# Three PSUM banks for the maximum pass and two for the transposed scores, in an attention kernel with relative positions

## The chip, the cores and the metric

The kernel runs on one core of one Trainium2 chip. The metric is the device time of one execution in microseconds; of several executions the median is given.

## What is computed

The reference is a transformer block with adaptive layer norm: attention with relative positions, then a routed feed-forward part. The attention part, around which the change lies, is, for 16 batches of 1024 positions with 16 heads of 16 channels (the scaling and shift of the norm are left out here):

```
scores = einsum('bihd,bjhd->bhij', Q, K) * 0.25
scores = scores + einsum('bihd,ijd->bhij', Q, rel_k[clip(j - i, -32, 32) + 32]) * 0.25
attn   = softmax(scores, axis=-1)
ctx    = einsum('bhij,bjhd->bihd', attn, V) + einsum('bhij,ijd->bihd', attn, rel_v[...])
out    = ctx @ Wo.T + b_o
```

The relative term differs from a constant only where |j - i| < 32, that is in a band ("the window") around the diagonal; outside the band it is one of two constants per query row.

## The kernel before, in words

There are three stages: `project` (norm, Q, K, V), `attend`, `ffn`. The change is in `attend` alone. It works on 64 groups, a group being one batch and 4 of its heads (`HB = 4`). For every head of a group the 1024 x 1024 scores are made twice on TensorE:

- **Rows** (`score_rows`, matmuls at L925): a tile has 128 queries on the partitions and 512 keys in the columns. Its matmul is followed by one to three small matmuls against an identity (also L925) that add the band, for tiles that hold a part of the diagonal ("heavy" tiles; the others are "light"). VectorE takes the maximum over the 512 columns (`tile_max`, L1141). It serves the next group: its row maxima must be known before that group's exponentials.
- **Columns** (`score_cols`, L939), the transposed scores: 128 keys on the partitions and 512 queries in the columns, with the maximum of each query already subtracted by extra rows of the matmul. VectorE adds the band in the tiles that hold a part of it (L1178, in place in PSUM), and ScalarE takes the exponential to SBUF (L1106). From there TensorE multiplies with the values (`values`, L950).

A group has 64 tiles of each kind (`NT = 64`), numbered t. The transposed tiles come in 16 quads of 4 heads each (`QUADS`); 10 of them touch the band (window quads: numbers 0, 2, 3, 4, 6, 7, 8, 10, 11, 12) and 6 do not (far quads: 1, 5, 9, 13, 14, 15). TensorE's order is written out by hand in `step`: columns of tile t of this group, then rows of tile t of the next group, for t from 0 to 63; after the fourth tile of quad q the `values` matmuls of quad q - 1; after tile 3 the `join` of the group before (L990), which adds the relative values to the context, whereupon ScalarE copies the context out (`context_out`, L1088); in every second group, after each even tile from 14 to 60, one slice of the band table of later groups (`table`, L898), which ScalarE copies out (L1071). These are called table groups here (31 of the 64, g = 0, 2, ..., 60); the others are plain groups. At the group's end come `relative_values` (L965 to L970) with `turn_max` in the middle, and the first tile of the next group follows.

VectorE's order is: add the band of tile t (window quads only), then the maximum of rows tile t. ScalarE's order is: exponential of tile t, then a copy of a table slice or of the context where there is one.

All in flight lies in the 8 banks of PSUM, each 128 x 512 in fp32: banks 0 and 1 hold the context of the group; banks 2 and 3 the rows tiles in turn (`S_BANKS`); banks 6, 4, 5 the transposed tiles in turn (`ST_BANKS`); bank 7 the table slices and the turned maxima (`SPARE`); banks 4 and 5 (`RELV_BANK` and the next) hold the relative values at the group's end. TensorE waits ahead of each tile for its bank, in program order:

```
if t >= 3:
    pe.wait_ge(exp_ok, t - 2)
elif t >= 1:
    pe.wait_ge(relv_free, t)
score_cols(t, b4, b3)
...
if t >= 2:
    pe.wait_ge(s_free, t - 1)
score_rows(t, n4, n3)
```

`exp_ok` counts the exponentials, so columns tile t waits for exponential t - 3; `s_free` counts the maxima, so rows tile t waits for maximum t - 2. `relv_free` is raised by ScalarE when it has copied each half of the relative values out (L1124).

Of the kernel before, what the change touches and what calls it, by code (L numbers as in the profile page):

```python
# [26 lines left out]
ALU = mybir.AluOpType  # L27
ACT = mybir.ActivationFunctionType
# [9 lines left out]
HB = 4  # L38
NG = H // HB
CH = 512  # L40
# [711 lines left out]
def attend(nc, dr, w, ngroups=B * NG):  # L752


    with ExitStack() as ctx:
# [20 lines left out]
        pp = ctx.enter_context(nc.psum_tensor("pp", [P, 8 * CH], F32))  # L776
        bank = lambda n: pp[:, n * CH:(n + 1) * CH]
        ctxT = pp[:, 0:2 * CH]
        S_BANKS, ST_BANKS, RELV_BANK, SPARE = (2, 3), (6, 4, 5), 4, 7
        EARLY_BANKS = (4, 5, 6, 7)  # L780

        q_in, k_in = w["q_in"], w["k_in"]
# [97 lines left out]
        def _(pe):  # L880
# [20 lines left out]
            def score_rows(t, b4, b3):  # L901

                if t == 0:
                    pe.wait_ge(k_in[b3], 16 * len(K_PARTS))
                    pe.sem_inc(k_in[b3], -16 * len(K_PARTS))
                h, ib, c = t // (NB * NC), t // NC % NB, t % NC
                out = bank(S_BANKS[t % 2])
                mms = []
                for j in range(2):
                    lo, hi = (c * CH, min((c + 1) * CH, (ib + 1) * P)) if j == 0 else (max(c * CH, (ib + 1) * P), (c + 1) * CH)  # L910
                    rows = (ROWS, C_ROWS)[j]
                    if lo < hi:
                        mms.append((out[:, lo - c * CH:hi - c * CH], queries(qpk[0:rows, b4], h, ib * P, ib * P + P),
                                    kpk[0:rows, b3, h * S + lo:h * S + hi]))
                if ib // 4 == c:
                    o = ib % 4 * P
                    mms.append((out[:, o:o + P], top[:, b4, h, ib, R:R + P], w["identb"][:]))
                if ib and (ib - 1) // 4 == c:
                    o = (ib - 1) % 4 * P + P - R
                    mms.append((out[0:R, o:o + R], top[:, b4, h, ib - 1, R + P:XW], w["identb"][:, P - R:P]))  # L920
                if ib < NB - 1 and (ib + 1) // 4 == c:
                    o = (ib + 1) % 4 * P
                    mms.append((out[P - R:P, o:o + R], top[:, b4, h, ib + 1, 0:R], w["identb"][:, 0:R]))
                for n, (o, l, r) in enumerate(mms):
                    mm = pe.matmul(o, l, r, start=(n == 0), stop=(n == len(mms) - 1), skip_group_check=True)  # L925
                mm.then_inc(s_full, 1)

            def score_cols(t, b4, b3):

                (jb, c), h = QUADS[t // HB], t % HB  # L930
                out = bank(ST_BANKS[t % 3])
                at = h * S + jb * P
                parts = [(far, *part) for far, lo, hi in pieces(jb, c) for part in whole_pairs(lo, hi)]
                for n, (far, lo, hi) in enumerate(parts):
                    rows = C_ROWS if far else M_ROWS
                    to = out[:, lo - c * CH:hi - c * CH]
                    if hi - lo > P:
                        to = to.rearrange("p (n o a) -> p n o a", a=P, o=2)
                    mm = pe.matmul(to, kpk[0:rows, b3, at:at + P], queries(qpk[0:rows, b4], h, lo, hi),  # L939
                                   start=(n == 0), stop=True, skip_group_check=True)  # L940
                mm.then_inc(st_win if WIN[t // HB] else st_plain, 1)
# [55 lines left out]
            pe.wait_ge(dt_ok, DF)  # L997
            pe.sem_inc(dt_ok, -DF)
            for t in range(NT):
                if t >= 2:  # L1000
                    pe.wait_ge(s_free, t - 1)
                score_rows(t, 0, 0)
            pe.wait_ge(s_free, NT)
            pe.sem_inc(s_free, -NT)
# [6 lines left out]
            def step(g, i, first, left):  # L1011
                b4, n4, b3, n3, b2 = i % Q_BUFS, (i + 1) % Q_BUFS, i % K_BUFS, (i + 1) % K_BUFS, i % 2
                tables = with_tables(i, left)
                pe.wait_ge(m_in, 32)
                pe.sem_inc(m_in, -32)  # L1015
                for t in range(NT):
                    if t >= 3:
                        pe.wait_ge(exp_ok, t - 2)
                    elif t >= 1:
                        pe.wait_ge(relv_free, t)  # L1020
                    score_cols(t, b4, b3)
                    if left >= 1:
                        if t == 0 and i % UNIT == UNIT - 1:
                            pe.wait_ge(dt_ok, DF)
                            pe.sem_inc(dt_ok, -DF)
                        if t >= 2:
                            pe.wait_ge(s_free, t - 1)
                        score_rows(t, n4, n3)

                    if t % HB == 3 and t > HB:  # L1030
                        if t // HB == 1:
                            pe.sem_inc(relv_free, -2)
                            pe.wait_ge(v_ok[b2], 1)
                            pe.sem_inc(v_ok[b2], -1)
                            pe.wait_ge(ctx_pe, 1)
                            pe.sem_inc(ctx_pe, -1)
                        values(t // HB - 1, b2)
                    if t == JOIN_AT and not first:
                        join()
                    if t in TABLE_AT and tables:  # L1040
                        table(TABLE_AT[t], (i + UNIT) % Q_BUFS)
                pe.wait_ge(exp_ok, NT)
                pe.sem_inc(exp_ok, -NT)  # L1043
                values(NQ - 1, b2)
                pe.wait_ge(pwin_ok, 1)
                pe.sem_inc(pwin_ok, -1)
                relative_values(0, R // 4, b4)
                if tables:
                    pe.wait_ge(dt_ok, DF)
                if left >= 1:  # L1050
                    pe.wait_ge(s_free, NT)
                    pe.sem_inc(s_free, -NT)
                    turn_max()
                relative_values(R // 4, R, b4)
# [7 lines left out]
        def _(act):  # L1062
# [31 lines left out]
            def step(g, i, first, left):  # L1094
                n_win = n_plain = 0
                for t in range(NT):
                    q = t // HB
                    if t % HB == 0 and q >= RING:
                        ring_free(q - RING)
                    if WIN[q]:  # L1100
                        n_win += 1
                        act.wait_ge(added, n_win)
                    else:
                        n_plain += 1
                        act.wait_ge(st_plain, n_plain)
                    act.activation(prob[:, q % RING * HB + t % HB], bank(ST_BANKS[t % 3]), ACT.Exp,  # L1106
                                   scale=SCALE).then_inc(exp_ok, 1)
                    if t in TABLE_AT and with_tables(i, left):
                        table_out(TABLE_AT[t], (i + UNIT) % Q_BUFS)
                    if t == JOIN_AT and not first:  # L1110
                        context_out()
                act.sem_inc(added, -n_win)
                act.sem_inc(st_plain, -n_plain)
                act.wait_ge(win_ok, NWIN)
                act.wait_ge(pv_ok, NQ)
                act.sem_inc(win_ok, -NWIN)
                act.sem_inc(pv_ok, -NQ)
                if left >= 2:
                    act.sem_inc(bufs_free, 1)
                half = R // 2  # L1120
                act.wait_ge(ctxs_free, 1)
                for k in range(2):
                    act.wait_ge(relv_full, k + 1)
                    act.activation(relvs[:, k * half:(k + 1) * half].rearrange("p a h i -> p (a h i)"),  # L1124
                                   bank(RELV_BANK + k), ACT.Copy).then_inc(act_step, 1)
                    act.wait_ge(act_step, k + 1)
                    act.sem_inc(relv_free, 1)
                act.sem_inc(relvs_ok, 1)
                act.sem_inc(relv_full, -2)
                act.sem_inc(act_step, -2)  # L1130
# [7 lines left out]
        def _(v):  # L1138
            def tile_max(t):
                v.wait_ge(s_full, t + 1)  # L1140
                v.tensor_reduce(tmax[:, t // NC, t % NC:t % NC + 1], bank(S_BANKS[t % 2]), AX, ALU.max).then_inc(s_free, 1)  # L1141

            def row_max():

# [23 lines left out]
            def step(g, i, first, left):  # L1168
                n_win = 0
                for t in range(NT):  # L1170
                    (jb, c), h = QUADS[t // HB], t % HB
                    if WIN[t // HB]:
                        n_win += 1
                        v.wait_ge(st_win, n_win)
                        lo, hi = window(jb, c)
                        x0 = lo - jb * P + R
                        cols = bank(ST_BANKS[t % 3])[:, lo - c * CH:hi - c * CH]
                        v.tensor_tensor(cols, cols, dt[:, i % Q_BUFS, h, jb, x0:x0 + hi - lo], ALU.add).then_inc(added, 1)  # L1178
                    if left >= 1:
                        tile_max(t)  # L1180
# [634 lines left out]
```

## Time and profile before

| | us |
|---|---|
| median of 3 runs | 6430.7 |
| lowest, highest | 6424.8, 6431.85 |
| the profiled execution, its own time | 6416.28 |
| the profiled execution, its span | 6414.5 |
| busy: TensorE matmul | 5926.0 |
| busy: VectorE | 4336.5 |
| busy: ScalarE | 3321.3 |

The span is what the trace covers. A matmul is pipelined and its end in the trace is modelled, so TensorE is counted as busy where one matmul's end covers the wait of the next: the distances between the starts of its instructions are what to read.

### The profile page before, as it was taken

The page shows a single profiled execution, that of the slowest core. Times are in us where ns is not written, and L with a number is a line of the kernel's source. Part 1 is how long each engine was busy: PE and PEld are TensorE (multiplying, and loading weights), DVE is VectorE, ACT ScalarE, POOL GpSimd, SP SyncE. Part 2 cuts the span into 40 slices and gives each one's busy share as a digit, 9 for nine tenths or more (in the row PEclk, how much of TensorE's full clock was granted, in tenths as well). Part 3 has the DMA queues.
Part 4 walks back from the last instruction along what each step waited for, and adds up shares of the span by engine and source line. Part 5 has one row for each costly group of instructions (what it writes and reads, how often), then busy time and mean ns, then how long its engine had stood idle before and what let it go on. Part 6 is the DMA issues. An engine that isn't in the chain of part 4 may idle for free. (4 is left out here: it accounts for less than half of the span.)

```text
span 6414.5 us, 164034 instructions
## 1 busy us (share of the span) xinstructions
PE 5926.0 (92%) x67980; PEld 3184.8 (50%) x67980; DVE 4336.5 (68%) x9391; ACT 3321.3 (52%) x5811; POOL 1269.9 (20%) x1297
## 2 busy tenths in 40 slices
PE   5987999999999999999999999999999999678987
PEld 2543455555455555455554545555554554345554
DVE  5675766666666766666666666766666667377885
ACT  3553555555555555555555555555555555322222
POOL 3443111111111111111111111111111111133333
PEclk8997999999999999999999999999999999889998
DMA  3455122222222222222222222222222220224443
GB/s 126 173 176 130 18 39 40 40 39 36 36 36 37 36 36 36 36 38 38 43 39 36 36 36 37 36 36 36 39 44 37 38 36 21 68 91 140 134 130 96
DMA packets 283112, 377.95 MB, mean 59 GB/s; under 512 B 131102, under 2 KB 218368, under 8 KB 269572
## 3 DMA queue, kind: packets, MB, share of 16 engines
q1 hardware_dynamic: 270084, 342.40, 24.7%
q0 software_dynamic: 12288, 25.21, 1.6%
q8 instruction: 521, 8.54, 0.6%
q14 instruction: 219, 1.79, 0.1%
HBM read 244.04 MB, written 129.62 MB: 58 GB/s over the span
## 5 line engine op out<-in xcount | busy, mean ns | idle before, releaser
L1141 DVE TENSOR_REDUCE tmax<-pp 128x1 f32<-128x512 f32 x4096 | 2775.6, 686 | 678.0 <-PE pp L925 616.9
L1106 ACT ACTIVATE prob<-pp 128x512 f32<-128x512 f32 x4096 | 2382.4, 598 | 1200.7 <-DVE pp L1178 750.0
L939 PE MATMUL pp<-qpk,kpk 98*128 98x512 bf16 (+5 forms) x6656 | 1648.2, 310 | 38.9 <-PEq L1015 20.0
L925 PE MATMUL pp<-kpk,qpk 96*128 96x512 bf16 (+7 forms) x5632 | 1601.9, 329 | 40.4 <-DVE tmax L1141 20.8
L1178 DVE TENSOR_TENSOR pp<-pp,dt 128x160 f32<-128x160 f32 (+2 forms) x2560 | 798.9, 313 | 691.2 <-PE pp L939 675.9
L1222 POOL COPY dt<-prob 128x768 f32<-128x768 f32 (+2 forms) x640 | 434.5, 679 | 4139.4 <-PE pp L950 4139.4
L950 PE MATMUL pp<-prob,vs 128*17 128x512 f32 (+3 forms) x11264 | 1082.0, 484 | 0.2 <-PEq L1043 0.2
L939 PEld LDWEIGHTS pp<-qpk,kpk 98*128 98x128 bf16 (+1 forms) x6656 | 557.0, 100 | 826.3 <-ACT prob L1106 519.6
L925 PE MATMUL pp<-identb,dt 128*32 128x32 bf16 (+1 forms) x5632 | 804.7, 202 | 2.2 <-issue 2.2
L925 PEld LDWEIGHTS pp<-kpk,qpk 96*128 96x128 bf16 (+1 forms) x5632 | 529.4, 100 | 491.6 <-DVE tmax L1141 325.2
L925 PEld LDWEIGHTS pp<-identb,dt 128*32 128x32 bf16 (+1 forms) x5632 | 446.7, 96 | 657.3 <-issue 545.3
L965 PE MATMUL pp<-dt,rvt 128*16 128x32 f32 x16384 | 524.8, 244 | 45.2 <-issue 43.9
L965 PEld LDWEIGHTS pp<-dt,rvt 128*16 128x16 f32 x16384 | 493.4, 107 | 108.4 <-issue 108.0
L968 PE MATMUL pp<-dt,rvt 128*16 128x28 f32 x4096 | 511.4, 244 | 16.0 <-issue 16.0
L970 PE MATMUL pp<-dt,rvt 128*16 128x28 f32 x4096 | 508.8, 243 | 9.5 <-issue 9.4
L898 PE MATMUL pp<-qpk,rkp 96*128 96x64 bf16 x6144 | 474.1, 233 | 34.7 <-PEq L888 34.7
L1071 ACT ACTIVATE dt<-pp 128x512 f32<-128x512 f32 (+1 forms) x768 | 440.8, 580 | 81.6 <-PE pp L898 72.8
L1124 ACT ACTIVATE ctxs<-pp 128x512 f32<-128x512 f32 x128 | 77.9, 609 | 684.1 <-PE pp L970 684.1
L898 PEld LDWEIGHTS pp<-qpk,rkp 96*128 96x128 bf16 x6144 | 367.8, 111 | 104.9 <-issue 35.4
L970 PEld LDWEIGHTS pp<-dt,rvt 128*16 128x16 f32 x4096 | 370.0, 118 | 14.9 <-issue 14.9
L968 PEld LDWEIGHTS pp<-dt,rvt 128*16 128x16 f32 x4096 | 355.1, 115 | 15.1 <-issue 15.1
L950 PEld LDWEIGHTS pp<-prob,vs 128*17 128x17 f32 x11264 | 265.8, 116 | 164.1 <-issue 142.7
(143 smaller groups left out, 4789.4 us busy)
## 6 DMA issues: line engine op xcount, KB each, us to landing
qpk<-q_parts SPq DMA_DIRECT2D x384, 128.0 KB
kpk<-k_parts SPq DMA_DIRECT2D x384, 128.0 KB, 7.1
xin<-in_L_attn_x_dram SPq DMA_DIRECT2D x32, 1024.0 KB, 5.7
rb<-recip_by_head SPq DMA_DIRECT2D x256, 128.0 KB, 2.7
q_parts<-part SPq DMA_DIRECT2D x96, 256.0 KB, 2.2
k_parts<-part SPq DMA_DIRECT2D x96, 256.0 KB, 2.3
v_by_block<-vout SPq DMA_DIRECT2D x128, 128.0 KB, 1.7
rb<-v_by_block SPq DMA_DIRECT2D x64, 256.0 KB, 7.1
```

The costliest lines, as they stand in the source:

```text
L898: mm = pe.matmul(out[:, k], w["rkp"][0:ROWS, at:at + P], q[:, a], start=True, stop=True)
L925: mm = pe.matmul(o, l, r, start=(n == 0), stop=(n == len(mms) - 1), skip_group_check=True)
L939: mm = pe.matmul(to, kpk[0:rows, b3, at:at + P], queries(qpk[0:rows, b4], h, lo, hi), start=(n == 0), stop=True, skip_group_check=True)
L950: mm = pe.matmul(ctxT[32 * h:32 * h + DK + 1, lo:hi], vs[:, b2, jb, :, far * HB + h], prob[:, q % RING * HB + h, lo - c * CH:hi - c * CH], ...
L965: pe.matmul(out[32 * q:32 * q + DK], w["rvt"][:, XW - 1 - x], win[:, :, :, x], start=True, stop=(0 < q < 3), skip_group_check=True)
L968: pe.matmul(out[0:DK, :, 1:NB], w["rvt"][:, XW - 1 - x], win[:, :, 0:NB - 1, x], start=False, stop=True, skip_group_check=True)
L970: mm = pe.matmul(out[96:96 + DK, :, 0:NB - 1], w["rvt"][:, XW - 1 - a], win[:, :, 1:NB, a], start=False, stop=True, skip_group_check=True)
L1071: act.activation(to[:, :, j0:j1, x0:x0 + XF], src[:, :, i0:i0 + j1 - j0, :], ACT.Copy).then_inc(dt_ok, 1)
L1106: act.activation(prob[:, q % RING * HB + t % HB], bank(ST_BANKS[t % 3]), ACT.Exp, scale=SCALE).then_inc(exp_ok, 1)
L1141: v.tensor_reduce(tmax[:, t // NC, t % NC:t % NC + 1], bank(S_BANKS[t % 2]), AX, ALU.max).then_inc(s_free, 1)
L1178: v.tensor_tensor(cols, cols, dt[:, i % Q_BUFS, h, jb, x0:x0 + hi - lo], ALU.add).then_inc(added, 1)
L1222: pool.tensor_copy(dt[:, b4, :, jb, x0:x0 + hi - lo], prob[:, s0:s0 + HB, lo - c * CH:hi - c * CH]).then_inc(pool_step, 1)
```

## The change

Bank 4 goes from the transposed tiles to the rows tiles. The relative values move from banks 4 and 5 to 5 and 6, and the waits follow: a columns tile waits for the exponential of the tile two before, a rows tile for the maximum of the tile three before. Nothing is computed differently and no instruction that does work is added or removed.

```
@@ attend
-        S_BANKS, ST_BANKS, RELV_BANK, SPARE = (2, 3), (6, 4, 5), 4, 7
+        S_BANKS, ST_BANKS, RELV_BANK, SPARE = (2, 3, 4), (5, 6), 5, 7
@@ score_rows, and tile_max on VectorE
-                out = bank(S_BANKS[t % 2])
+                out = bank(S_BANKS[t % 3])
@@ score_cols, and the exponential and the band's add
-                out = bank(ST_BANKS[t % 3])
+                out = bank(ST_BANKS[t % 2])
@@ TensorE, the first group's rows tiles
-                if t >= 2:
-                    pe.wait_ge(s_free, t - 1)
+                if t >= 3:
+                    pe.wait_ge(s_free, t - 2)
                 score_rows(t, 0, 0)
@@ TensorE, step
-                    if t >= 3:
-                        pe.wait_ge(exp_ok, t - 2)
-                    elif t >= 1:
-                        pe.wait_ge(relv_free, t)
+                    if t >= 2:
+                        pe.wait_ge(exp_ok, t - 1)
+                    else:
+                        pe.wait_ge(relv_free, t + 1)
                     score_cols(t, b4, b3)
                     if left >= 1:
...
-                        if t >= 2:
-                            pe.wait_ge(s_free, t - 1)
+                        if t >= 3:
+                            pe.wait_ge(s_free, t - 2)
                         score_rows(t, n4, n3)
```

## Rows read from the trace of the kernel before

**Rows 1.** The page, its first part: busy time by engine.
```profile
PE 5926.0 (92%) x67980; PEld 3184.8 (50%) x67980; DVE 4336.5 (68%) x9391; ACT 3321.3 (52%) x5811; POOL 1269.9 (20%) x1297
```
**Rows 2.** The page, groups of instructions: xcount | busy us, mean ns of one | idle before.
```profile
L1141 DVE TENSOR_REDUCE tmax<-pp 128x1 f32<-128x512 f32 x4096 | 2775.6, 686 | 678.0 <-PE pp L925 616.9
L1106 ACT ACTIVATE prob<-pp 128x512 f32<-128x512 f32 x4096 | 2382.4, 598 | 1200.7 <-DVE pp L1178 750.0
```
**Rows 3.** The waits: who waited for whom, us in total, times, longest.
```profile
PEld pp L939 <- ACT prob L1106: 519.6, 745, 1.9
PEld pp L925 <- DVE tmax L1141: 325.2, 742, 0.8
```
**Rows 4.** Windows: busy us of PE, PEld, DVE, ACT, POOL; PEclk; DMA share; GB/s.
```profile
2965.80:3046.10 80.30, 79.98 (x1101) 44.82 (x1099) 53.57 (x109) 49.86 (x91) 11.36 (x13) 0.96 0.20 33
3046.10:3116.90 70.80, 69.65 (x907) 33.43 (x906) 51.33 (x109) 39.41 (x68) 11.36 (x13) 1.00 0.24 40
3116.90:3196.50 79.60, 78.52 (x1100) 44.32 (x1099) 53.02 (x109) 49.83 (x91) 11.37 (x13) 1.00 0.21 36
...
659.50:5488.60 4829.10, 4697.85 (x62967) 2453.34 (x62965) 3298.54 (x6804) 2808.10 (x4965) 711.21 (x816) 0.99 0.22 36
```
**Rows 5.** Timeline, window quad 8 of a plain group: start us, duration us, what.
```profile
3077.84 0.60 ACT L1106 ACTIVATE prob<-pp 128x512 f32<-128x512 f32 x1 [0.87 <-DVE pp L1178]
...
3078.16 0.39 PE L939 MATMUL pp<-qpk,kpk 98*128 98x512 bf16 x1
...
3078.56 0.40 PE L925 MATMUL pp<-kpk,qpk 96*128 96x256 bf16 x2
3078.65 0.68 DVE L1141 TENSOR_REDUCE tmax<-pp 128x1 f32<-128x512 f32 x1
3078.78 0.60 ACT L1106 ACTIVATE prob<-pp 128x512 f32<-128x512 f32 x1 [0.34 <-DVE pp L1178]
...
3079.07 0.40 PE L939 MATMUL pp<-qpk,kpk 98*128 98x512 bf16 x1
...
3079.39 0.39 PE L925 MATMUL pp<-kpk,qpk 101*128 101x512 bf16 x1
```
**Rows 6.** Timeline, the far quad 9 behind it.
```profile
3081.23 1.74 ACT L1106 ACTIVATE prob<-pp 128x512 f32<-128x512 f32 x3 [0.20 <-POOLq L1225]
...
3081.91 0.39 PE L939 MATMUL pp<-qpk,kpk 98*128 98x512 bf16 x1
3082.31 0.39 PE L925 MATMUL pp<-kpk,qpk 96*128 96x512 bf16 x1
```
**Rows 7.** Timeline, quad 1 of the same group, behind the join.
```profile
3052.34 0.39 PE L939 MATMUL pp<-qpk,kpk 98*128 98x512 bf16 x1
3052.73 2.06 ACT L1106 ACTIVATE prob<-pp 128x512 f32<-128x512 f32 x4 [0.25 <-PE pp L939]
...
3053.38 0.40 PE L939 MATMUL pp<-qpk,kpk 98*128 98x512 bf16 x1
3053.62 0.38 PE L925 MATMUL pp<-kpk,qpk 101*128 101x512 bf16 x1
```
**Rows 8.** Timeline, quad 0 at the start of another plain group.
```profile
3267.73 0.60 ACT L1124 ACTIVATE ctxs<-pp 128x512 f32<-128x512 f32 x1 [4.62 <-PE pp L970]
...
3268.65 0.60 ACT L1106 ACTIVATE prob<-pp 128x512 f32<-128x512 f32 x1 [0.33 <-ACTq L1130]
...
3269.41 0.60 ACT L1106 ACTIVATE prob<-pp 128x512 f32<-128x512 f32 x1 [0.16 <-DVE pp L1178]
...
3270.02 0.39 PE L925 MATMUL pp<-kpk,qpk 101*128 101x512 bf16 x1
```
**Rows 9.** Timeline, window quad 11 of a table group.
```profile
3166.19 0.60 ACT L1106 ACTIVATE prob<-pp 128x512 f32<-128x512 f32 x1
...
3166.85 0.41 PE L939 MATMUL pp<-qpk,kpk 101*128 101x256 bf16 x2
```
**Rows 10.** Timeline, a fourth columns tile of the last group, which has no rows tiles.
```profile
5509.32 0.40 PE L939 MATMUL pp<-qpk,kpk 98*128 98x512 bf16 x1 [0.55 <-ACT prob L1106]
```

More of the change, by code:

```diff
@@ L1105, in step @@
                         act.wait_ge(st_plain, n_plain)
-                    act.activation(prob[:, q % RING * HB + t % HB], bank(ST_BANKS[t % 3]), ACT.Exp,
+                    act.activation(prob[:, q % RING * HB + t % HB], bank(ST_BANKS[t % 2]), ACT.Exp,
                                    scale=SCALE).then_inc(exp_ok, 1)
@@ L1140, in tile_max @@
                 v.wait_ge(s_full, t + 1)
-                v.tensor_reduce(tmax[:, t // NC, t % NC:t % NC + 1], bank(S_BANKS[t % 2]), AX, ALU.max).then_inc(s_free, 1)
+                v.tensor_reduce(tmax[:, t // NC, t % NC:t % NC + 1], bank(S_BANKS[t % 3]), AX, ALU.max).then_inc(s_free, 1)
             def row_max():
@@ L1176, in step @@
                         x0 = lo - jb * P + R
-                        cols = bank(ST_BANKS[t % 3])[:, lo - c * CH:hi - c * CH]
+                        cols = bank(ST_BANKS[t % 2])[:, lo - c * CH:hi - c * CH]
                         v.tensor_tensor(cols, cols, dt[:, i % Q_BUFS, h, jb, x0:x0 + hi - lo], ALU.add).then_inc(added, 1)
```

## The prediction, made before the changed kernel was run

> **What bounds the kernel now.** I read the page first, for which engine is full: TensorE, 92% busy by its matmuls, against 68% and 52% for VectorE and ScalarE [rows 1]. The groups give the two durations that matter: a maximum takes 0.686 us, an exponential 0.598 [rows 2]. The list of waits shows what TensorE waits for: columns tiles wait for exponentials, rows tiles for maxima, each some 745 times [rows 3]. Those sums can't be used as losses: they count the weight load's idle time, during which earlier matmuls still stream. So I went to windows, one group each: a plain group takes 70.8 us and a table group 79.6 with VectorE busy for 51 to 53 of them and ScalarE for 39 to 50 [rows 4]: nobody but TensorE is full, but TensorE has holes. The timeline shows where. All that follows is read from distances between starts.
>
> A rows tile that waits for nothing starts 0.24 behind its columns tile (3053.62 after 3053.38) [rows 7]. In a window quad of a plain group [rows 5] the third one starts 0.40 behind (3078.56 after 3078.16), the fourth 0.32 behind (3079.39 after 3079.07). The fourth starts 0.06 after the second maximum ends (3078.65 + 0.68 = 3079.33). That is the two-bank limit of the maximum pass at work: 0.16 + 0.08 = 0.24 lost per window quad. In a far quad the third rows tile alone is late, 0.40 instead of 0.24 [rows 6]: 0.16 lost. Then `values` keeps TensorE at work for a while, in which VectorE and ScalarE catch up; each quad starts with both idle.
>
> **The change, part by part.** Instructions are neither added nor removed, so each term is a start that moves. TensorE works in program order, so a columns tile that waits for its bank holds back the rows tile behind it and all that follows; the same goes the other way round.
>
> *1. The third bank of the maximum pass.* The waits just described end: rows tile t then needs maximum t - 3, which in [rows 5] is long past. By itself this gives 0.24 per window quad and 0.16 per far quad.
>
> *2. Two banks for the transposed tiles, window quads of plain groups.* From [rows 7] comes the price of a wait: the fourth columns tile there starts at 3053.38, and the first exponential of that quad ended one duration after 3052.73, at 3053.33, so a columns tile starts 0.05 after the exponential that frees its bank. In [rows 5] the first exponential ends at 3078.44 and the second at 3079.38. Now the third columns tile can't start before 3078.49 (it did at 3078.16), its rows tile starts at 3078.73, and 0.51 later (the distance from 3078.56 to 3079.07, a heavy tile) TensorE is ready at 3079.24 for the fourth columns tile; but that waits for the second exponential, until 3079.43. Its rows tile starts at 3079.67, not 3079.39: the quad is **0.28 us longer**, although the maximum's waits are gone. The reason is simple: the exponential and the maximum of a window tile both start behind VectorE's add of the band and end together (3079.38 and 3079.33). The wait ends at the same moment as before, but ahead of the columns tile and not ahead of the rows tile, so one columns tile's 0.24 is no longer hidden beside it. VectorE's order (add, maximum, add) sets this moment, and nothing in the change moves it. Ten such quads: +2.8 per plain group. The bounds for one: 0 if the wait did not move, and 0.33 if the shift of the third columns tile (3078.49 against 3078.16) were carried on in full.
>
> *3. Far quads of plain groups.* No add stands between matmul and exponential there. The first exponential ends at 3081.83 (3081.23 + 0.60), so the third columns tile may start at 3081.88, and it started at 3081.91 [rows 6]: it fits by 0.03. So the gain of 0.16 stays, in five of the six far quads: -0.8 per plain group. Were it late, the gain would go down to 0.
>
> *4. Quad 1, behind the join.* ScalarE copies the context before its first exponential, so the four exponentials start at 3052.73, when TensorE has three columns tiles out [rows 7]. With two banks the third columns tile, at 3052.34 now, waits for the end of the first exponential, to 3053.38. Its rows tile starts at 3053.62, and 0.5 later (a heavy tile again), at 3054.12, the fourth columns tile starts (the second exponential, in the merged row of four in 2.06, ended some 0.3 earlier). It started at 3053.38: **+0.74**, in every group but the first. The bounds are 0 and 1.04 (3053.38 against 3052.34).
>
> *5. Quad 0 and the relative values' banks.* Both transposed banks now hold relative values at the group's end. ScalarE's second copy ends at 3268.33 [rows 8]. The second columns tile waits for it and would start some 0.1 later than now; VectorE is still in the first maximum then, so this is hidden and I cost it at nothing, at most 0.3 if the release goes slowly. The first exponential ends at 3269.25, so the third columns tile starts at 3269.30, its rows tile at 3269.54, the fourth columns tile at 3270.06 (second exponential: 3270.01) and its rows tile at 3270.30, not 3270.02: the same +0.28 as in other window quads, and it is counted among the ten.
>
> *6. Table groups.* Up to tile 13 they run as plain ones: quads 0, 2 and 3 at +0.28 and quad 1 at +0.74, together +1.58. From then on a table slice lies between tiles and every wait is already past: in the tightest place the exponential of two tiles before ends at 3166.79 and the columns tile starts at 3166.85 [rows 9], 0.06 behind it, where 0.05 is enough. No gain and no loss there.
>
> *7. The last group* has no rows tiles and is a chain between columns, exponentials and `values`. TensorE stands idle there for 0.55 ahead of a fourth columns tile, until an exponential is done [rows 10], the quad's first. Now it must wait for the second, which ends one step later; four exponentials in a row took 2.06, so a step is (2.06 - 0.60) / 3 = 0.49 [rows 7]: 16 quads x 0.49 = 7.8.
>
> *8. The first group's rows tiles* are bound by VectorE at 0.686 each; a third bank changes nothing but the first few. Zero.
>
> The sum: 32 plain groups x (2.8 - 0.8 + 0.74 = 2.74) = 87.7; 31 table groups x 1.58 = 49.0; last group 7.8; less 0.7 for the first group, which has no join. Together +144. In the profiled execution that is 6416 + 144 = 6560; that execution took 14 us, 0.2%, less than the median of the runs, so against the median I say 6430.7 + 144 = **6575**, 2.2% slower.
>
> There is a rule against this sum. TensorE's holes in front of rows tiles repeat quad after quad [rows 5, 6]. The Trainium skill, "Perfetto Trace Analysis", section Optimization Strategy, says that consistent bubbles on the engine that should be full can mean too little PSUM for the next tile. By it the third bank goes where the bubble is, and the sum would be that of part 1 alone. I take the sum by rows, because they show that the bank taken away is the one that is needed next.
>
> **The rivals.**
>
> *A. The third bank pays (faster).* If the exponential of two tiles before were always done in time, part 1 alone would count: 32 x (10 x 0.24 + 5 x 0.16) = 102 and in table groups 31 x (3 x 0.24 + 0.16) = 27, so 6430.7 - 129 = **6302**. It speaks for it that the waits on maxima are as many as those on exponentials [rows 3]. Against it: the point that decides is whether the first exponential of a window quad ends before TensorE reaches the third columns tile, and it ends at 3078.44 against 3078.16 [rows 5]. The skill's rule on bubbles named above would have this outcome. Chance 0.05.
>
> *B. One wait replaces the other (little slower).* If in window quads the new wait merely took the old one's place, only the join, the far quads and the last group would count: 32 x (0.74 - 0.8) + 31 x 0.74 + 8 - 1 = 28, so **6459**. It needs a columns tile to start ahead of the exponential's end, against [rows 7]. Chance 0.10, and 0.03 more that gains and losses cancel within 0.2%.
>
> *C. The clock falls more often (slower still).* Over the attention stretch the granted clock was 0.99 of full speed [rows 4], so about 2% of 4829 us, near 100 us, went at the lower level, 1.2 GHz. A table group that began so (0.96) took 80.3 against 79.6 [rows 4], 0.7 more. If the new waits at the start of every group brought it on in all of them, some 48 more (I count 100 us as some 15 times of 7 us, an estimate), it would add 48 x 0.7 = 34, and at most half of 7 us each, 168, if nothing ran beside it. So **6609 to 6743**. The Trainium skill, "TensorE: Matmul & The Clock Gate", section A second HAM failure mode: psum-queue depth-cycling, describes a kernel whose cycling through PSUM banks left short idle times that made the clock go up and down; by that rule this rival would come true. The trace before has such holes in every plain quad and stays at 0.99, so I give it 0.15.
>
> The forecast itself has 0.67.
>
> **How the numbers follow.** A difference of 0.2% (13 us) is about what a measurement of this kernel can tell from no change. Slower by more: forecast, B and C, 0.67 + 0.10 + 0.15 = 0.92; within: 0.03; faster: 0.05. The bounds of the parts: without the far quads' gain +26 (6601); window quads at 0.33, +20; the join at 0, -47 (6528). With most of C this makes 6530 to 6650; left out are A, the cancelling, B and the end of C, near 0.2.
>
> **What the changed profile would show.** In window quads of plain groups the third columns tile starts 0.05 behind the first exponential's end and the third rows tile 0.24 behind it; the quad lasts 0.28 longer. Far quads last 0.16 less. In quad 1 the third columns tile follows the first exponential. The waits on maxima vanish from the list and those on exponentials grow in number. A plain group gets some 2.7 us longer and a table group 1.6; if both grow alike, the step on table groups is wrong. If PEclk falls, C. I am wrong altogether if the exponentials of window tiles end ahead of the maxima, or if TensorE's starts in [rows 5] do not mark its real waits.

## The result, and the profile after

| | before | changed |
|---|---|---|
| median, 4 runs each | 6429.63 us | 6549.37 us |
| lowest, highest | 6424.8, 6431.85 | 6544.56, 6558.59 |
| ratio to before | | 1.0189, 95% interval 1.0171 to 1.0207 |
| span of the profiled execution | 6414.5 | 6556.8 |

The kernel is 120 us slower in the median (110 to 133 by the interval of the ratio); 6575 was forecast, with 6530 to 6650 as the range. The two profiled executions lie further apart, 142.3 us, because that of the changed kernel was the slowest of its four and that of the kernel before was quicker than the median of its own. The trace is compared below, so its parts add up to 142 and not to 120.

The page of the changed kernel (groups of instructions: busy us, mean ns of one, then idle time before them and its releaser):

```profile
PE 5903.4 (90%) x67980; PEld 3166.1 (48%) x67980; DVE 4333.9 (66%) x9391; ACT 3337.1 (51%) x5811; POOL 1269.8 (19%) x1297
...
L1141 DVE TENSOR_REDUCE tmax<-pp 128x1 f32<-128x512 f32 x4096 | 2754.4, 686 | 743.6 <-PE pp L925 699.1
L1106 ACT ACTIVATE prob<-pp 128x512 f32<-128x512 f32 x4096 | 2399.3, 597 | 1306.3 <-DVE pp L1178 837.2
```

Every engine did the same number of instructions, at the same 686 and 597 ns [rows 2], and each has a smaller share of a longer span: nothing works longer, everybody waits longer. Whom TensorE waits for is in the list of waits:

```profile
PEld pp L939 <- ACT prob L1106: 958.7, 1562, 2.2
```

Columns tiles wait for exponentials 1562 times, against 745 [rows 3], and the line of rows tiles that wait for maxima, 742 times before, has shrunk to one wait of 0.3 us. The count doubled mainly because each window quad of plain groups, and the first three of table groups, now has two such waits (32 x 10 x 2 + 31 x 3 x 2 = 826), where it had two on maxima.

The windows, one group each and then the whole stretch of groups 0 to 62:

```profile
3101.60:3175.70 74.10, 68.98 (x907) 32.74 (x906) 51.26 (x109) 39.60 (x68) 11.34 (x13) 1.00 0.24 38
3175.70:3257.40 81.70, 78.60 (x1100) 44.47 (x1098) 53.09 (x109) 50.12 (x91) 11.36 (x13) 1.00 0.23 37
```

```profile
650.90:5617.00 4966.10, 4675.46 (x62966) 2434.01 (x62964) 3294.76 (x6803) 2822.75 (x4964) 710.75 (x816) 0.99 0.22 35
```

The plain group takes 74.1 against 70.8 and the table group 81.7 against 79.6 [rows 4]. Single groups vary, mostly at their start; the mean of 28 of either kind (groups 4 to 60), from first exponential to first exponential, went from 72.40 to 74.98 (+2.58) and from 81.26 to 83.01 (+1.75). The stretch went from 4829.1 to 4966.1 [rows 4], +137.0, at the same granted clock, 0.99. The parts of the 142: +2.5 ahead of the first group's rows tiles, -11.1 in them, +137.0, +10.3 in the last group, +3.7 behind it.

The same window quad 8 of a plain group, in the changed kernel (timeline: start us, duration us, what, idle time before it):

```profile
3135.75 0.60 ACT L1106 ACTIVATE prob<-pp 128x512 f32<-128x512 f32 x1 [1.13 <-DVE pp L1178]
...
3136.40 0.40 PE L939 MATMUL pp<-qpk,kpk 98*128 98x512 bf16 x1 [0.16 <-ACT prob L1106]
3136.57 0.68 DVE L1141 TENSOR_REDUCE tmax<-pp 128x1 f32<-128x512 f32 x1
3136.64 0.39 PE L925 MATMUL pp<-kpk,qpk 96*128 96x256 bf16 x2
3136.69 0.60 ACT L1106 ACTIVATE prob<-pp 128x512 f32<-128x512 f32 x1 [0.34 <-DVE pp L1178]
...
3137.34 0.40 PE L939 MATMUL pp<-qpk,kpk 98*128 98x512 bf16 x1
...
3137.58 0.38 PE L925 MATMUL pp<-kpk,qpk 101*128 101x512 bf16 x1
...
3138.89 0.40 PE L939 MATMUL pp<-qpk,kpk 98*128 98x512 bf16 x1
3139.13 0.38 PE L925 MATMUL pp<-kpk,qpk 96*128 96x384 bf16 x2
```

The third columns tile starts 0.05 behind the first exponential's end (3135.75 + 0.60 = 3136.35), the fourth 0.05 behind the second's (3137.29). Both rows tiles follow at 0.24: they wait for nothing now. The second maximum (3136.57 + 0.68 = 3137.25) ends beside the second exponential, as in [rows 5]. The last two lines are the first tiles of quad 9. Its columns tile starts 1.31 behind the last rows tile of quad 8, and before the change 1.32 behind it (3080.71 less 3079.39), so what quad 8 lost is not made up:

```profile
3080.71 0.40 PE L939 MATMUL pp<-qpk,kpk 98*128 98x512 bf16 x1
```

Quad 1, behind the join:

```profile
3107.91 0.40 PE L939 MATMUL pp<-qpk,kpk 98*128 98x512 bf16 x1
...
3108.79 2.41 ACT L1106 ACTIVATE prob<-pp 128x512 f32<-128x512 f32 x4 [0.28 <-ACTq L1090]
3109.44 0.40 PE L939 MATMUL pp<-qpk,kpk 98*128 98x512 bf16 x1 [0.92 <-ACT prob L1106]
...
3110.17 0.40 PE L939 MATMUL pp<-qpk,kpk 98*128 98x512 bf16 x1
```

TensorE stands idle for 0.92 ahead of the third columns tile, which starts 0.05 behind the first exponential; in [rows 7] that tile had long started and the fourth one waited. In quad 11 of the table group behind it nothing is changed:

```profile
3226.32 0.60 ACT L1106 ACTIVATE prob<-pp 128x512 f32<-128x512 f32 x1
...
3226.98 0.41 PE L939 MATMUL pp<-qpk,kpk 101*128 101x256 bf16 x2
```

The distance is 0.66 as in [rows 9]. And one place that no row ahead of the prediction shows, VectorE in the first group's rows tiles, before the change and after it:

```profile
601.85 1.29 DVE L1141 TENSOR_REDUCE tmax<-pp 128x1 f32<-128x512 f32 x2 [12.46 <-PE pp L925]
603.50 1.29 DVE L1141 TENSOR_REDUCE tmax<-pp 128x1 f32<-128x512 f32 x2 [0.36 <-PE pp L925]
605.15 1.29 DVE L1141 TENSOR_REDUCE tmax<-pp 128x1 f32<-128x512 f32 x2 [0.36 <-PE pp L925]
```

```profile
604.32 40.76 DVE L1141 TENSOR_REDUCE tmax<-pp 128x1 f32<-128x512 f32 x64 [12.31 <-PE pp L925]
```

With two banks VectorE did maxima in pairs and stood idle for 0.36 before most pairs; with three it did all 64 in one go.

### The profile page after: what moved, and what is told of

It is laid out like the page before. It is cut to its first block and busy times, and to the rows that moved or that the text cites. A ratio compares the mean times of both kernels' runs of the same rounds, so it can differ in the third digit from the quotient of the medians.

```text
span 6556.8 us, 164034 instructions
## 1 busy us (share of the span) xinstructions
PE 5903.4 (90%) x67980; PEld 3166.1 (48%) x67980; DVE 4333.9 (66%) x9391; ACT 3337.1 (51%) x5811; POOL 1269.8 (19%) x1297
## 5 line engine op out<-in xcount | busy, mean ns | idle before, releaser
L939 PEld LDWEIGHTS pp<-qpk,kpk 98*128 98x128 bf16 (+1 forms) x6656 | 535.9, 99 | 1234.0 <-ACT prob L1106 958.7
L925 PEld LDWEIGHTS pp<-kpk,qpk 96*128 96x128 bf16 (+1 forms) x5632 | 555.5, 100 | 164.3 <-issue 13.8
```

## The experiments

To see every term by itself I took the length of each quad from the trace, from its predecessor's last rows tile to its own (quad 0: from the group's first columns tile), and the median of it over 28 groups of either kind, here in us:

```
quad               0    1    2    3    4    5    6    7    8    9   10   11   12   13   14   15
plain before    2.42 6.39 3.71 3.71 3.81 3.66 3.58 3.49 3.80 3.66 3.71 3.71 3.81 3.66 3.58 3.43
plain changed   2.96 7.15 3.99 3.98 4.09 3.47 3.82 3.76 4.07 3.46 3.99 3.98 4.09 3.47 3.41 3.28
table before    2.42 6.39 3.71 3.80 4.46 4.37 4.33 4.17 4.43 4.37 4.34 4.19 4.48 4.36 4.32 3.88
table changed   2.70 7.14 3.99 4.12 4.46 4.37 4.33 4.17 4.43 4.37 4.34 4.19 4.48 4.36 4.32 3.82
```

Quad 0 varies from group to group (2.42 to 3.69 in plain groups before), as some groups begin at the lower clock; undisturbed plain groups of the changed kernel have 2.70 there. In groups 7, 19, 31 and 43 the first exponential comes some 0.3 later than in others, before the change too; only the new wait lets TensorE feel it, and quad 0 takes 2.96 to 2.98 there. Why it comes later is open. Where a quad's difference is named below, it is one of these medians.

**The wait alone, by kind of quad.** Three kernels keep all banks as before and only wait as the changed kernel does, each in one kind of quad. They compute the same as before.

```
-                    if t >= 3:
+                    if t >= 2 and (WIN[t // HB]):
+                        if t == 2:
+                            pe.wait_ge(relv_free, t)
+                        pe.wait_ge(exp_ok, t - 1)
+                    elif t >= 3:
                         pe.wait_ge(exp_ok, t - 2)
```

In window quads:

> Banks as before the change; in window quads alone a columns tile waits for the exponential of two tiles before instead of three. Theory (the lost bank costs through this wait, because the exponential ends together with the maximum and now stands ahead of the columns tile): +0.28 us in each of 10 window quads of 32 plain groups, in 3 of each of 31 table groups and about 5 us in the last group, together +120 us. Rival (the price is the join behind which ScalarE copies the context): under +20 us. Rival (the price is the placement of the banks or the clock, not a wait): 0.

Measured: 6543.38 us, ratio 1.0183 (1.0166 to 1.0200), +117 us. The window quads of plain groups are longer by 0.24 to 0.28, quads 2 and 3 of table groups by 0.28 and 0.31, and all others keep their length within 0.01 (quad 0 aside). Theory held; both rivals are out. This wait, with nothing else changed, makes as large a loss as the whole change does, in which the price of quad 1 comes on top and the third bank gives some back.

In quad 1, with `t // HB == 1` as the condition:

> Banks as before the change; the stricter wait in quad 1, behind the join, alone. Theory: +0.6 to 0.76 us in 62 groups, together +38 to +47 us. Rival (one wait takes the place of another and nothing is lost): 0. Rival (the join is nearly all of the price): over +100 us.

Measured: 6475.61 us, ratio 1.0080 (1.0063 to 1.0097), +49 us. Quad 1 is 0.73 longer in both kinds of group, and all others stay within 0.01. The 49 lies just above the 38 to 47 expected; 62 x 0.73 = 45 is inside the interval (40 to 62).

In the other far quads, with `not WIN[t // HB] and t // HB != 1`:

> Banks as before the change; the stricter wait in the five far quads that don't follow the join. Theory: the exponential is over 0.03 us before the third columns tile needs it, so only the last group is longer, +2.5 us, no difference that can be measured. Rival (a second transposed bank less costs wherever tiles are in flight): 5 x 0.28 us in plain groups, +45 us or more.

Measured: 6430.47 us, ratio 1.0007 (0.9997 to 1.0016), no difference. The margin of 0.03 us in far quads is real: quads 5, 9, 13, 14 and 15 keep their length within 0.01, in each of the 31 plain groups. The last group alone is longer, by 2.1 (2.5 expected).

In tiles 16 to 63 of table groups, with `tables and t >= 16`:

> Banks as before the change; the stricter wait for transposed tiles 16 to 63 of table groups alone. Theory: a table slice lies between the tiles there and each wait is already past, by 0.01 us in the tightest place, so 0. Rival (the margins are an average and many of the 31 x 48 waits bite): 31 x 9 window and far quads at 0.1 us and more, +30 us or more.

Measured: 6423.52 us, ratio 1.0002 (0.9992 to 1.0013). Even a margin of 0.01 holds: quads 4 to 15 keep their lengths, in each of the 31 groups. One wait does bite, at tile 63: that columns tile had started 0.05 ahead of the end of exponential 61 and starts 0.06 behind it now. It costs nothing, since the rows tile behind it waits for a maximum in any case.

**Bank 4 for nobody.** The changed kernel, with its waits for transposed tiles, but two banks for the maximum pass:

```
-        S_BANKS, ST_BANKS, RELV_BANK, SPARE = (2, 3, 4), (5, 6), 5, 7
+        S_BANKS, ST_BANKS, RELV_BANK, SPARE = (2, 3), (5, 6), 5, 7
...
-                        if t >= 3:
-                            pe.wait_ge(s_free, t - 2)
+                        if t >= 2:
+                            pe.wait_ge(s_free, t - 1)
```

> The changed kernel with bank 4 used by nobody: two banks for the maximum pass and two for the transposed scores. Theory: it loses what the third bank of the maximum pass gives, 0.18 us in five far quads of 32 plain groups and 11 us in the first group's rows tiles, so 40 us slower than the changed kernel and about 165 us slower than before, which is also the sum of the three runs with the wait alone. Rival (three banks for the rows give nothing once the transposed tiles have two): the time of the changed kernel, +120 us.

Measured: 6588.4 us, ratio 1.0252 (1.0235 to 1.0269), +162 us, and the three runs with the wait alone add up to 117 + 49 + 4 = 170; the interval of each is 6 to 11 us to either side. So no price of the bank as such is seen beside that of the wait. Against the changed kernel it is 39 us slower: the far quads of its plain groups are 0.15 to 0.19 longer (28 us in all), its window quads the same, and the first group's rows tiles take 11 us more (51.80 for the 64 maxima against 40.76). That is what the third bank gives beside two transposed ones, and it is a quarter of what the lost one takes.

**Where the third bank was to be had for nothing.** Bank 7 holds table slices in every second group and turned maxima at a group's end; in plain groups and in the first group's rows tiles it lies idle while rows tiles are made. For these runs each kind of group gets a list of its rows banks, and the wait ahead of a tile is for the last tile in the same bank:

```
+        two = [(2, 3)[t % 2] for t in range(NT)]
+        three = [(2, 3, SPARE)[t % 3] for t in range(NT)]
+        FIRST_OF, PLAIN_OF, TABLE_OF = three, three, three[:12] + two[12:]
...
-                        if t >= 2:
-                            pe.wait_ge(s_free, t - 1)
-                        score_rows(t, n4, n3)
+                        if before(of, t):
+                            pe.wait_ge(s_free, before(of, t))
+                        score_rows(t, n4, n3, of)
```

The first group's rows tiles alone (`three, two, two`):

> The kernel before, with bank 7 as a third bank for the rows tiles of the first group alone, where it is idle. Theory: VectorE was not full there with two banks (64 maxima in some 52 us against 41 with three in the changed kernel), so -11 us. Rival (the 11 us of the changed kernel's trace are a difference between executions): 0.

Measured: 6419.79 us, ratio 0.9986 (0.9977 to 0.9995), -10 us, with the 64 maxima in 40.76 us as in the changed kernel.

Plain groups alone (`two, three, two`):

> The kernel before, with bank 7 as a third bank for the rows tiles in plain groups, where it holds no table slice; the transposed tiles keep three. Theory: part 1 of the prediction without its price, 10 x 0.24 + 5 x 0.16 = 3.2 us in each of 32 plain groups, -102 us. Rival (VectorE's order of add and maximum sets the pace of window quads whatever the banks, so that only far quads gain): 5 x 0.16 x 32, -26 us.

Measured: 6314.75 us, ratio 0.9821 (0.9806 to 0.9836), -115 us. Window quads are shorter by 0.17 to 0.44, far quads by 0.17 to 0.20, a plain group in all by 3.64 (32 x 3.64 = 116). It is more than the 3.2 expected because the ten window quads give 2.69 for 2.4, quad 11 alone 0.44, and five far quads give 0.94 for 0.8.

All three together, as in the diff:

> Both of the above, and in table groups bank 7 as the third one up to rows tile 11, ahead of the first table slice. Theory: -11 - 102 and up to 0.87 us in each of 31 table groups (27 us), together -140 us. Rival (the gains meet the next wait, on VectorE): half of it, -70 us.

Measured: 6299.42 us, ratio 0.9795 (0.9780 to 0.9810), -130 us, the opposite of the change and as large. The table groups gave less than the 27 us hoped for: quads 0 and 2 are shorter by 0.26 and 0.29, but quad 3, from whose first tile on there are two banks again, is 0.25 longer, so that 0.3 x 31 = 9 us are left. The trace shows what quad 3 waits for, here in group 32:

```profile
3066.24 0.68 DVE L1150 TENSOR_REDUCE tmax<-pp 128x1 f32<-128x512 f32 x1
...
3066.45 0.40 PE L947 MATMUL pp<-qpk,kpk 101*128 101x256 bf16 x2
...
3066.97 0.10 PEld L933 LDWEIGHTS pp<-kpk,qpk 96*128 96x128 bf16 x1 [0.42 <-DVE tmax L1150]
3066.98 0.39 PE L933 MATMUL pp<-kpk,qpk 96*128 96x512 bf16 x1
```

Rows tile 14 starts 0.53 behind its columns tile, and 0.06 behind the end of the maximum of tile 12 (3066.92), for whose bank it waits. Counted from columns tile 8, that maximum ends at 5.16 in the median of the table groups, and at 5.18 in the kernel before: TensorE came 0.29 sooner, VectorE only 0.02. So the rival of this run, that the gains meet the next wait on VectorE, came true in table groups. Two groups of this kernel, a plain one and a table one:

```profile
2984.50:3052.10 67.60, 66.67 (x907) 33.59 (x905) 50.12 (x109) 39.11 (x67) 11.36 (x13) 1.00 0.25 41
3052.10:3132.10 80.00, 78.27 (x1100) 44.59 (x1099) 52.94 (x109) 49.84 (x91) 11.37 (x13) 1.00 0.23 36
```

The plain one is 3.2 shorter than in [rows 4].

**The copy of the context.** What makes quad 1 dear is that ScalarE copies the context ahead of its first exponential. In the changed kernel the copy was moved behind exponential 5:

```
-                    if t == JOIN_AT and not first:
+                    if t == JOIN_AT + 2 and not first:
                         context_out()
```

> The changed kernel, with ScalarE's copy of the context behind exponential 5 instead of 3, so that the first two exponentials behind the join free their banks before it. Theory: columns tiles 6 and 7 no longer wait; the values matmuls then wait for the copy instead, about 0.4 us less than the tiles lost, so -25 us against the changed kernel, +95 us against before. Rival (the price of quad 1 is not ScalarE's copy): 0 against the changed kernel, +120 us.

Measured: 6509.55 us, ratio to before 1.0118 (1.0103 to 1.0134): 40 us less than the changed kernel, whose own ratio was 1.0189. Quad 1 is 1.09 shorter and quad 2 0.48 longer; that the copy makes quad 1 dear is confirmed, the size was underrated.

The same edit in the kernel with three banks for both:

> The kernel with three banks for both, with ScalarE's copy of the context behind exponential 5. Theory: the late copy paid in the changed kernel only because two banks made columns tiles wait 0.8 us and more behind the join; with three they wait 0.14 us there, while the values matmuls wait 0.47 us for the late copy, so +0.33 x 62 = +20 us against the kernel with three banks, about 110 us faster than before. Rival (the late copy is good in itself): -40 us as it was in the changed kernel.

Measured: 6293.22 us, ratio 0.9802 (0.9780 to 0.9823), the same as without it (0.9795). Here my expectation of +20 us was wrong. Quad 1 without the edit, in the kernel with three banks:

```profile
2990.49 0.39 PE L947 MATMUL pp<-qpk,kpk 98*128 98x512 bf16 x1
2990.72 0.38 PE L933 MATMUL pp<-kpk,qpk 96*128 96x512 bf16 x1
2990.89 2.06 ACT L1115 ACTIVATE prob<-pp 128x512 f32<-128x512 f32 x4 [0.25 <-PE pp L947]
...
2991.54 0.40 PE L947 MATMUL pp<-qpk,kpk 98*128 98x512 bf16 x1 [0.26 <-ACT prob L1115]
```

And with it:

```profile
2984.76 1.02 ACT L1097 ACTIVATE ctxs<-pp 128x1024 f32<-128x1024 f32 x1
2985.01 0.40 PE L947 MATMUL pp<-qpk,kpk 98*128 98x512 bf16 x1
...
2986.05 1.07 PE L958 MATMUL pp<-prob,vs 128*17 128x512 f32 x8 [0.30 <-PEq L1045]
```

I had taken the fourth columns tile's wait, 0.14, from the kernel before. But there the rows tile ahead of it waits for a maximum; with three banks it no longer does, TensorE comes sooner and waits longer for the same exponential (2991.54 less 2990.72 is 0.82 where 0.50 would do, a wait of 0.32). So the edit makes quad 1 0.32 shorter and quad 2 0.49 longer, at the `values` matmuls, which wait for the copy to end at 2985.78. That should still leave +0.17 in 62 groups, 10 us; the ratios, with intervals of 0.15 to 0.2%, can't tell it from nothing.

## Why the prediction was right, and where it was not

- *Part 1, the third bank of the maximum pass.* Right as a mechanism: but for the one of 0.3 us, no rows tile waits for a maximum in the changed trace, and where the bank is given without taking one, it brings 115 us. The size was 12% low (3.2 said, 3.6 found in a plain group), since quad 8 stood for all window quads and quad 9 for all far ones.
- *Part 2, window quads.* Right: the ten window quads of plain groups are longer by 0.24 to 0.28 (0.28 said; quad 0 where it starts undisturbed), and quad 8 shows exactly the distances worked out. The run with this wait alone gives +117 of the expected 120.
- *Part 3, far quads.* Right: 0.15 to 0.20 shorter (0.16 said). The margin of 0.03 held.
- *Part 4, the join.* Right: 0.76 in plain and 0.75 in table groups (0.74 said).
- *Part 5, quad 0 and the relative values.* In groups that start undisturbed the second columns tile starts at 0.80, not 0.74, behind the first, and the last rows tile at 2.70, not 2.42, as worked out. The group of [rows 8] is a table group, number 34, and not a plain one; quad 0 is alike in both (2.42).
- *Part 6, table groups.* Right: quads 4 to 14 keep their lengths, quads 0 to 3 take 0.28, 0.75, 0.28 and 0.32 more and quad 15 0.06 less, together 1.57, where 1.58 was said (the mean of whole table groups, starts and all, rose by 1.75). That every wait there was already past is not quite so: the one at tile 63 was not, by 0.11, but it is hidden, as the run with tiles 16 to 63 shows.
- *Part 7, the last group.* +10.3, where 7.8 was said. Most quads of this group take 0.49 more, as said. The excess lies in quads 2, 3 and 4, which take 1.75, 1.74 and 0.69 more, together 2.7 above three steps of 0.49, and there the granted clock fell (windows as in [rows 4]: the first 9.3 us of the group, the stretch at the lower level, the rest; then the whole group before the change):

```profile
5617.00:5626.30 9.30, 6.89 (x80) 2.61 (x79) 1.00 (x3) 5.49 (x9) 0.00 (x0) 1.00 0.02 4
5626.30:5636.50 10.20, 8.79 (x54) 3.05 (x50) 3.40 (x10) 4.36 (x8) 1.55 (x2) 0.50 0.18 53
5636.50:5673.70 37.20, 27.51 (x207) 8.43 (x206) 7.80 (x28) 26.05 (x48) 7.61 (x9) 1.00 0.05 8
```

```profile
5488.60:5535.00 46.40, 37.11 (x334) 13.21 (x333) 10.95 (x39) 34.13 (x65) 9.11 (x11) 1.00 0.07 19
```

  So the missed term is rival C's, in this one group. The kernel with two banks for either kind has the same fall there and the same excess (+10.3); the three runs with the wait alone have neither, and give 4.9 + 0.5 + 2.1 = 7.5, which with the 2.7 makes 10.2.
- *Part 8, the first group's rows tiles.* Wrong. I costed a third bank at zero because VectorE seemed the limit at 0.686 each. It took 51.8 us for 64 maxima, 0.81 each, and stood idle between pairs; three banks bring it to 40.8, 0.64 each. VectorE's rows of that stretch in the trace before show it. The granted clock there was 0.50 with two banks and with three, so it is not what differs. The run with this alone gives -10 us. This step would have brought the sum from 144 to 133, nearer to the 120 of the medians.
- *The sum.* The groups gave +137.0 in the trace for 136 worked out, and that they agree so closely is in part luck: plain groups grew by 2.58 where 2.74 was said (5 us too much in 32 groups), table groups by 1.75 where 1.58 was said (5 us too little in 31). The medians differ by 120 (110 to 133) where 144 was said. Part 8 explains 11 of the 24. The other 13 are about what single executions of one kernel differ by (14 us among the four of the changed kernel), and what makes them differ stays open.
- *The rivals.* A (three banks pay) is out for this change. Three banks with none taken away gave -130 where A says -129, which is partly chance: of the 130, 10 come from the first group's rows tiles, which A leaves out, and the table groups gave 9 for its 27, with the third bank up to tile 11 only. The Trainium skill's "Perfetto Trace Analysis", section Optimization Strategy, that consistent bubbles can mean too little PSUM for the next tile, was right of the bubble; it doesn't follow that a bank may be taken from the neighbour. B (one wait replaces the other) is refuted by the run with the wait in window quads. C (the clock falls) did not come in groups 0 to 62: 0.99 in both traces, with 19 stretches at the lower level in each beside the one that covers the first group's start (123 us before, 130 after, where C counted some 15 of 7 us), though TensorE now has more and longer holes, one behind every join (0.92 us in the group shown). What the Trainium skill's "TensorE: Matmul & The Clock Gate", section A second HAM failure mode: psum-queue depth-cycling, describes is not seen in these groups; the last group had one fall, at a cost of some 2.7 us (part 7).

## What to carry to other kernels

When two pipelines share an in-order engine and a pool of banks, compare when each bank comes free with when it is asked for, tile by tile: moving a bank pays only if the tiles that lose it will then wait for less time than the tiles that get it wait now. If both banks come free at the same moment, the wait that stands earlier in the program order costs more (here 0.24 to 0.28 us in a window quad), because it also holds back the work behind it. Look first for a bank that lies idle in some stages: here one that holds table slices in every second group gave 2% without costing anybody.

A wait read from a trace is the wait with all others in place; take one away and the next grows, as the fourth columns tile's did, from 0.14 to 0.32.

## What was not expected of the hardware

In the first group's rows tiles, where the granted clock was 0.50 in a window from 598 to 662 us, two banks left VectorE idle for 0.36 us before most pairs of maxima, and 64 of them took 51.8 us; with three banks 40.8. That stretch also differs from the groups in that no columns tiles stand between its rows tiles; which of the two makes VectorE idle was not tested. Margins of 0.01 and 0.03 us between an exponential's end and the tile that waits for it held in all groups: in the trace of the kernel before no quad from 4 to 15 of a table group, and none of the five far quads of a plain group, differs by more than 0.01 from the median of its kind. So a recurrence of starts, worked from one quad, came within 0.04 us of the change of every quad of a plain group that starts undisturbed.
